# Two attention layers on one core: the value-times-output products of heads 20 to 31 as split products

**Profile.** How to read it: one execution, slowest core, us unless ns; L and a number is a source line. 1 busy time by engine, 2 the same in 40 slices (tenths; PEclk the granted TensorE clock), 3 DMA queues, 4 the chain that set the end, 5 groups by cost and what they waited for, 6 DMA issues and landing times.

```text
span 366.8 us, 6528 instructions
## 1 busy us (share of the span) xinstructions
PE 356.0 (97%) x2156; PEld 277.4 (76%) x2156; DVE 266.6 (73%) x437; ACT 205.2 (56%) x414; POOL 76.2 (21%) x154
## 2 busy tenths in 40 slices
PE   8999999999999999999999999999999999999996
PEld 7778878778876666666788889875567666779896
DVE  1796886985978887988873586557888898484451
ACT  3466676766777524444477777753544438654320
POOL 1040522513504115211110100000111142416000
PEclk9999999999999999999999999999999999999999
DMA  7990530530501514200011666601000000000001
GB/s 232 351 241 18 170 117 2 172 110 4 167 8 35 185 69 143 89 0 0 0 47 41 172 205 203 197 4 57 0 2 0 0 0 3 0 0 30 29 2 57
DMA packets 19896, 28.98 MB, mean 79 GB/s; under 512 B 6528, under 2 KB 15520, under 8 KB 19488
## 3 DMA queue, kind: packets, MB, share of 16 engines
q1 hardware_dynamic: 18784, 28.55, 24.8%
q10 hardware_dynamic: 1088, 0.12, 0.2%
HBM read 27.58 MB, written 1.08 MB: 78 GB/s over the span
## 4 chain that ended last, share of the span: by engine, by line
PE 75%; DVE 12%; ACT 4%; issue 3%; DMA 3%; POOL 2%; DVEq 0%; POOLq 0%; ACTq 0%
PE bank L1329 29%; PE s_banks L1329 21%; PE s_banks L1334 4%; PE s_banks L1335 4%; PE s_banks L1336 4%; PE bank L1397 3%; PE bank L1657 2%; PE bank L1335 2%; PE bank L1336 2%; PE bank L1334 2%; DMA BQ<-key_terms 2%; DVE mx L1141 1%; DVE sm L1150 1%; DVE sx L1137 1%; DMA key_terms<-bq_stage 1%
## 5 line engine op out<-in xcount | busy, mean ns | idle before, releaser
L1329 PE MATMUL bank<-VW,pT 128*128 128x256 f32 (+1 forms) x256 | 59.7, 385 | 2.7 <-ACT pT L767 1.6
L1329 PE MATMUL s_banks<-AC,hT 128*128 (+1 forms) x124 | 56.2, 594 | 0.5 <-ACT hT L665 0.5
L1329 PEld LDWEIGHTS bank<-VW,pT 128*128 128x128 f32 x256 | 47.2, 190 | 12.5 <-issue 2.8
L1329 PEld LDWEIGHTS s_banks<-AC,hT 128*128 128x128 f32 x124 | 23.1, 190 | 23.1 <-issue 21.7
L443 POOL TENSOR_TENSOR ve<-mv,eps 128x1 f32<-128x1 f32 x20 | 4.0, 199 | 158.7 <-DVE mv L907 158.7
L1329 PE MATMUL s_banks<-ctxT,ring 128*128 128x256 f32 x144 | 35.1, 384 | 0.0
L1329 PE MATMUL bank<-ring,vT 128*128 128x256 f32 x128 | 33.0, 382 | 0.5
L1329 PEld LDWEIGHTS s_banks<-ctxT,ring 128*128 128x128 f32 x144 | 26.2, 190 | 5.0 <-issue 2.0
L956 DVE TENSOR_TENSOR scores_sb<-s_banks,mask 128x1024 f32<-128x1024 f32 x16 | 19.5, 1220 | 12.5 <-PE s_banks L1329 12.5
L761 ACT ACTIVATE pxm<-pxm,rs 128x64 f32<-128x64 f32 x56 | 14.9, 337 | 23.4 <-DVE rs L1152 23.4
L767 ACT COPY pT<-bank 128x512 f32<-128x512 f32 x32 | 17.4, 588 | 18.5 <-PE bank L1657 18.4
(11 more groups left out here) (168 smaller groups left out, 810.0 us busy)
## 6 DMA issues: line engine op xcount, KB each, us to landing
ring<-in_heads_dram SPq DMA_DIRECT2D x20, 512.0 KB, 3.5
ring<-in_heads_dram SPq DMA_DIRECT2D x24, 256.0 KB, 3.0
BQ<-key_terms SPq DMA_DIRECT2D x8, 512.0 KB, 3.8
fc<-in_fc_dram SPq DMA_DIRECT2D x2, 1024.0 KB, 6.5
X<-in_x_tok_dram SPq DMA_DIRECT2D x1, 1024.0 KB, 10.5
out_dram<-X SPq DMA_DIRECT2D x8, 128.0 KB, 1.9
xT<-in_xT_dram SPq DMA_DIRECT2D x1, 768.0 KB, 11.6
rows<-in_rows_dram SPq DMA_DIRECT2D x4, 128.0 KB, 8.1
```

The lines of the kernel that those rows point to most:

```text
L1329: return nc.tensor.matmul(out, lhsT, rhs, start=(k == 0), stop=(k == n - 1), **kw)
```

**Old kernel.**

| what | before |
|---|---|
| median of 3 runs, us | 368.23 (368.19 to 369.16) |
| profiled execution, us | 368.62 |
| its span, us | 366.8 |
| TensorE matmul busy | 356.0 us, 97% |
| VectorE busy | 266.6 us, 73% |
| ScalarE busy | 205.2 us, 56% |
| 205 to 245 us: TensorE / VectorE / ScalarE busy, us | 40.00 / 25.35 / 27.86 |
| TensorE clock, every slice | 9 (90% or more of full speed) |

**Computes.**

```python
kh = (kv_in @ wk + bk)            # 4 batches x 64 rows, 128 columns per head
vh = (kv_in @ wv + bv)
logits  = einsum(qh, kh) / sqrt(128)     # one more key: bias_k
weights = softmax(logits)
ctx = einsum(weights, vh)                # one more value: bias_v
out = ctx @ wo + bo
```

**Change tried.** VW of heads 20 to 31 becomes a split product (`vw3`). For it ScalarE casts the output weights of a head to a high part (`out_high`), VectorE takes their low part (`out_low`), vT is written as its high part, and VectorE takes vT's low part from PSUM (`values_low`). The second weight subtraction of a pair (`low`) stands after these. ScalarE's and TensorE's loops over the pairs are written out, and on ScalarE `first_exp` of the second layer stands after the last two AC copies.

```diff
@@ -181,6 +181,8 @@
         fc2h, fc2l = over("fc2h", [P, FC, D], "scores_sb", DC * F), over("fc2l", [P, FC, D], "kT0")
 
         wh, wl = (over(n, [P, SLOTS // 2, 2, 2, D], where) for n, where in (("wh", "xT"), ("wl", "mask")))
+        woh, wol = (over(n, [P, 2, D], "pT0", HP * P + i * 2 * D) for i, n in enumerate(("woh", "wol")))
+        vTh, vTl = over("vTh", [P, SLOTS, CK], "vT"), over("vTl", [P, 2, CK], "rows")
         ctxTh, ctxTl = over("ctxTh", [P, DC, CK], "z0"), over("ctxTl", [P, DC, CK], "o0_0")
 
         hTm = [z[:].rearrange("p (c t) -> p c t", c=DC) for z in (z0, z1)]
@@ -297,6 +299,7 @@
             sem(n) for n in ("hTm_mm", "hTm_out", "g_mm", "g_out", "y_mm", "y_done"))
         xb2_done = sem("xb2_done")
         kv_in = [sem(f"kv_in{w}") for w in range(SLOTS)]
+        v_lo, wo_hi, wo_lo = (sem(n) for n in ("v_lo", "wo_hi", "wo_lo"))
         ctx_hi, ctx_lo, w_hi, w_lo = (sem(n) for n in ("ctx_hi", "ctx_lo", "w_hi", "w_lo"))
         fc_hi, fc_lo, hTm_hi, hTm_lo, g_hi, g_lo = (
             sem(n) for n in ("fc_hi", "fc_lo", "hTm_hi", "hTm_lo", "g_hi", "g_lo"))
@@ -629,8 +632,9 @@
             def vT_copies(h, w, layer=0):
 
                 act.wait_ge(vT_mm, h + 2)
+                to = vTh if layer == 1 and h >= SPLIT_FROM else vT
                 for j in range(2):
-                    nc.scalar.activation(vT[:, w + j], vT_ps(layer, w + j), ACT.Identity,
+                    nc.scalar.activation(to[:, w + j], vT_ps(layer, w + j), ACT.Identity,
                                          bias=kv_cols[:, C_V, bass.ds(h + j, 1)]).then_inc(vT_out, 1)
 
             def ac_copy(h, hh, w, layer=0):
@@ -833,17 +837,28 @@
                 if not last:
                     vw_odd(h, hp, w, 1)
                     kT_copies(h + 2, after, 1)
+                if not last and h + 2 >= SPLIT_FROM:
+                    out_high(h + 2, after)
                 if high:
                     high(h + SLOTS, w)
                 ac_copy(h + 1, bass.ds(2 * at + 1, 1), w + 1, 1)
                 if not last:
                     vw_odd(h + 1, hp, w + 1, 1)
                     vT_copies(h + 2, after, 1)
+                    if h + 2 >= SPLIT_FROM:
+                        out_high(h + 3, after + 1)
                 if high:
                     high(h + SLOTS + 1, w + 1)
                 if last:
+                    first_exp(1)
                     for j in range(2):
                         vw_odd(h + j, hp, w + j, 1)
+
+            def out_high(h, w):
+
+                act.wait_ge(w_in[w], (h - w) * 4 + 16)
+                act.wait_ge(vw_mm, h - 1)
+                nc.scalar.copy(woh[:, w % 2], ring[w][:, W_O:]).then_inc(wo_hi, 1)
 
             def high(h, w):
 
@@ -855,12 +870,11 @@
             act.wait_ge(o_mm, TILES)
             nc.scalar.copy(ctxTh[:], ctxT[:]).then_inc(ctx_hi, 1)
             fc_high(3)
-            with act.Fori(SLOTS, LAYERS * SLOTS - 1) as r:
+            for r in range(SLOTS, LAYERS * SLOTS - 1):
                 for k in range(2):
                     pair1(2 * r + k, 2 * r + k - HP, 2 * k, high=high, group=r if k else None)
             pair1(LAYERS * HP - 2, HP - 2, 0)
             bqk_copy(LAYERS * B - 1, 1)
-            first_exp(1)
             pair1(LAYERS * HP - 1, HP - 1, 2, last=True)
             attention(1)
 
@@ -1248,14 +1262,33 @@
                 nc.vector.tensor_tensor(wl[:, w // 2, w % 2], kv_of(ring[w]), wh[:, w // 2, w % 2].bitcast(F32),
                                         ALU.subtract).then_inc(w_lo, 1)
 
+            def out_low(h, w):
+
+                dve.wait_ge(wo_hi, h - SPLIT_FROM + 1)
+                nc.vector.tensor_tensor(wol[:, w % 2], ring[w][:, W_O:], woh[:, w % 2].bitcast(F32), ALU.subtract)\
+                    .then_inc(wo_lo, 1)
+
+            def values_low(h, w):
+
+                for j in range(2):
+                    dve.wait_ge(vT_out, h + j + 1)
+                    nc.vector.scalar_tensor_tensor(vTl[:, j], vT_ps(1, w + j), kv_cols[:, C_V, h + j:h + j + 1],
+                                                   vTh[:, w + j].bitcast(F32), ALU.add, ALU.subtract).then_inc(v_lo, 1)
+
             def pair1(k, at, w, split=True):
 
                 h, hp = 2 * k, bass.ds(at, 1)
                 for j in range(2):
                     bias_v_add(h + j, w + j, 1)
                     vw_even(h + j, hp, w + j, 1)
-                    if split:
-                        low(h + SLOTS + j, w + j)
+                    if j == 0 and split:
+                        low(h + SLOTS, w)
+                    if h + 2 >= SPLIT_FROM:
+                        out_low(h + 2 + j, (w + 2) % SLOTS + j)
+                if h + 2 >= SPLIT_FROM:
+                    values_low(h + 2, (w + 2) % SLOTS)
+                if split:
+                    low(h + SLOTS + 1, w + 1)
 
             dve.wait_ge(hcols2_in, 16)
             dve.wait_ge(ctx_hi, 1)
@@ -1465,6 +1498,8 @@
             def vals3(h, w):
 
                 pe.wait_ge(vT_out, h - w % 2)
+                if h - w % 2 > SPLIT_FROM:
+                    pe.wait_ge(v_lo, h - w % 2 - SPLIT_FROM)
                 for c in range(DC):
                     at = slice(c * K, (c + 1) * K)
                     last = mm3(vT_ps(1, w), (wh[:, w // 2, w % 2, 1, at], wl[:, w // 2, w % 2, 1, at]),
@@ -1512,6 +1547,18 @@
                 for pair_of in range(2):
                     at = slice(pair_of * P, (pair_of + 1) * P)
                     last = mm(vw_ps(layer, w)[:, pair_of], vT[:, w, at], ring[w][:, W_O:], skip_group_check=True)
+                last.then_inc(vw_mm, 1)
+
+            def vw3(h, w):
+
+                pe.wait_ge(wo_lo, h - SPLIT_FROM + 1)
+                pe.wait_ge(v_lo, h - SPLIT_FROM + 1)
+                pe.wait_ge(vw_even_out, h - 1)
+                pe.wait_ge(vw_odd_out, h - 1)
+                for pair_of in range(2):
+                    at = slice(pair_of * P, (pair_of + 1) * P)
+                    last = mm3(vw_ps(1, w)[:, pair_of], (vTh[:, w, at], vTl[:, w % 2, at]), (woh[:, w % 2], wol[:, w % 2]),
+                               skip_group_check=True)
                 last.then_inc(vw_mm, 1)
 
             def hT_turn(ps, n, p):
@@ -1775,7 +1822,10 @@
                 for j in range(2):
                     if layer and j:
                         pe.wait_ge(half_sx, 2)
-                    vw(heads - 2 + j, SLOTS - 2 + j, 1 if layer else 2)
+                    if layer:
+                        vw3(heads - 2 + j, SLOTS - 2 + j)
+                    else:
+                        vw(heads - 2 + j, SLOTS - 2 + j, 2)
                 if layer:
                     first_scores(layer, 1)
                 pe.wait_ge(half_pm, 2 * layer + 1)
@@ -1792,6 +1842,7 @@
             def pair1(k, w, ahead=False, last=False, split=True, group=None):
 
                 h, after = 2 * k, (w + 2) % SLOTS
+                vw_of = vw3 if h >= SPLIT_FROM else partial(vw, layer=1)
                 keys_of, vals_of = (keys3, vals3) if split else (partial(keys, layer=1), partial(vals, layer=1))
                 if last:
                     for j in range(2):
@@ -1801,13 +1852,13 @@
                     bqk(group, 1)
                 ac(h, w, 1)
                 keys_of(h + 2, after)
-                vw(h, w, 1)
+                vw_of(h, w)
                 if ahead:
                     first_scores(1, 0)
                 keys_of(h + 3, after + 1)
                 ac(h + 1, w + 1, 1)
                 vals_of(h + 2, after)
-                vw(h + 1, w + 1, 1)
+                vw_of(h + 1, w + 1)
                 vals_of(h + 3, after + 1)
                 if ahead:
                     bqk(group, 1)
@@ -1817,7 +1868,7 @@
             pe.wait_ge(hT_out, DC * (TILES + 2))
             pair1(HP, 0, split=False)
             pe.wait_ge(ctx_lo, 1)
-            with pe.Fori(SLOTS, LAYERS * SLOTS - 2) as r:
+            for r in range(SLOTS, LAYERS * SLOTS - 2):
                 for k in range(1, 3):
                     pair1(2 * r + k, 2 * (k % 2), group=r if k == 1 else None)
             pair1(LAYERS * HP - 3, 2, group=LAYERS * B - 2)
```

**Outcome.** The kernel now needs 0.66% more time.

The kernel after takes 370.96 us (370.41 to 371.3) against 368.23 us before: a ratio of 1.0066, 95% interval 1.0051 to 1.0081, which is 1.9 to 3.0 us slower. Its profiled execution took 370.41 us, with a span of 368.6 us.

A forecast was written before the change was run, and what follows sets the result against it. TensorE was taken as nearly gapless, but bound at pair borders by the ScalarE and VectorE chain before the key products. Pair losses net of the saving, plus +0.4 at the border: +3 us less a little slack, 371.0 us, range 368.4 to 372.8.

The forecast's parts named there:

- A short wait in the trace before marked a path without slack: Between value products and the next pair's second key products: the 0.22 us wait already binds; the subtraction ends 0.9 us later.
- VW would wait for the low part of vT, by about 0.7 us: VW behind a pair's value products: due at 224.49, it would wait for vT's low part until about 225.2.
- Pairs without the bias product lose 0.8 us, the pair with first scores 0.7: Borders of pairs: the longer chain costs +0.8 us in each of two pairs, +0.7 with first scores, net of the saving.
- Pairs with the bias product lose 0.3 us each: Two pairs with the bias product: it hides most of the longer chain, leaving +0.3 us each, net of the saving.
- The last border, where the attention begins behind the last low parts, loses 0.4 us: Last border: the first softmax half, begun at 244.69, queues behind the low parts; part of that shows, about +0.4 us.
- The split products save about 1.6 us over twelve heads: VW products: fewer switches between the two kinds of product save 0.1 to 0.2 us a head, about 1.6 us.
- a little slack: Whole sum: taken off the +3 us to reach 371.0 us, with no size or place given.

**Why the prediction was right, and where it was not.**

The kernel became 2.73 us slower (370.96 against 368.23 us; 371.0 us was forecast) because the casts and low parts that the split product needs stand in series between the end of one pair's value products and the VW and key products of the next. Casting the output weights of each pair's second head ahead of the vT copies, with all work kept, took 1.6 us of the 2.7 back (369.35 us). The written-out loops and the moved exponential alone measured 368.29 us, as the kernel before, so they are not the cause. Making all the parts but multiplying in plain float32 measured 372.0 us, so the split product is not the cause either.

Step by step:

- *A short wait in the trace before marked a path without slack.* Right. TensorE had waited 0.22 us there for the low part of the next weights, behind a vT copy, a cast and a subtraction. The new operations went into that path, and the start of the key products, counted from the AC load before it, moved from 2.53 to 3.35 us, +0.82 us, where +0.9 was forecast (the forecast's own times for the subtraction, from 224.70 to near 225.7, make 1.0).
- *VW would wait for the low part of vT, by about 0.7 us.* Right: TensorE waited 0.72 to 0.73 us ahead of the split VW in three pairs.
- *Pairs without the bias product lose 0.8 us, the pair with first scores 0.7.* The mechanism held, with smaller sizes: +0.69 and +0.63, and +0.59 us (0.50 counted by TensorE's own loads).
- *Pairs with the bias product lose 0.3 us each.* This step failed. They lost nothing (0.00 and -0.02 us). The bias product covers the longer path up to waits of 0.18 and 0.20 us ahead of the key products, which in the first of these pairs start 2.57 us behind the AC load where 2.34 stood before. The split VW of the same pair make these 0.23 us good: behind each of them the next group's loads follow 0.1 us sooner, and the second VW is 0.04 us shorter, about 0.25 us together. After the change all four pairs, with and without the bias product, take 7.03 to 7.08 us: the path sets the pace, and the bias product costs no time.
- *The last border, where the attention begins behind the last low parts, loses 0.4 us.* Mis-sized: 0.63 us. The first softmax half started 2.29 us behind the vT copies where it had started with them; a wait of 1.72 us for key terms in the second half went away and hid the larger part. With the last two heads left plain the border was as short as before, and the kernel took 370.34 us.
- *The split products save about 1.6 us over twelve heads.* The price of one product was right, the sum was not. With the cast moved ahead, TensorE waited for no other engine in the pairs with the bias product, and they took 6.79 us where 7.06 stood before: about 0.13 us a head, as estimated. But putting the plain product back while keeping everything else cost only 0.87 us over the ten heads in pairs, and nothing at the border: mostly one product a pair. Between the two waits a shorter product gave nothing: with either kind of product the second key products started 3.35 us behind the AC load.

The terms as forecast add to 3.3 us; a little slack, for which no row was named, brought that to the 2.8 us of the forecast. The trace shows 2.52 us in their place: 1.9 us in the pairs, where 2.9 was forecast, and 0.63 us at the border, where 0.4 was. So the direction and the path were reasoned, but that the time came out within 0.1 us was luck: the errors partly cancelled.

**What to carry to other kernels.**

Splitting an operand that is produced late puts its low part on the path from producer to consumer (its high part was free here: the copies of vT took 0.84 us with and without the rounding). Price that path operation by operation, since here neither engine on it was full (VectorE 31.44, ScalarE 29.95 of 40 us busy). Casts of operands that arrive early, as these weights did, belong ahead of the late operand's copies in the same queue: that one move was worth 1.6 us here. A wait of only 0.2 us in the trace before marked the path that set the pace: made 0.82 us longer, it cost a pair 0.63 to 0.69 us, and nothing where a bias product in the same pair took up the slack.

**What the runs showed of the hardware that was not expected.**

Halving the width does not halve a VectorE subtraction. The 128x512 one took 688 ns, the 128x256 one 423 ns on average, where 0.35 us had been put down. The group rows of the kernel after, 205 to 245 us (busy us, mean ns):

```profile
L1262 DVE TENSOR_TENSOR wl<-ring,wh 128x512 fp32r<-128x512 f32 x10 | 6.9, 688 | 3.7 <-ACT wh L867 3.7
...
L1268 DVE TENSOR_TENSOR wol<-ring,woh 128x256 fp32r<-128x256 f32 x11 | 4.7, 423 | 4.6 <-ACT woh L861 4.6
```

The Trainium skill, "VectorE: DVE Perf Modes", section "The TRN2 errata — SBUF-src ops pay a fixed extra latency per instruction", gives (N + 151) / 0.96 ns for a float32 `tensor_tensor` add of N columns: 691 ns for 512 and, an estimate by the same formula, 424 ns for 256. The trace agrees for these subtractions. In a full queue the next operation starts before the end of the one in front: the vT low parts began 0.34 us after the start of the 0.43 us subtraction.

A product of three matmuls on split operands is hardly cheaper than one in plain float32. With no wait in between, TensorE went from VW to the key products in 0.72 us in the kernel after:

```profile
221.56 0.19 PEld L1367 LDWEIGHTS bank<-woh,vTh 128*128 128x128 f32 x1
...
222.28 0.19 PEld L1367 LDWEIGHTS s_banks<-ctxTh,wh 128*128 128x128 f32 x1
```

and in 0.76 us with the plain product, in the run that made the parts but did not use them:

```profile
222.55 0.74 PEld L1362 LDWEIGHTS bank<-ring,vTh 128*128 128x128 f32 x4
...
223.31 0.19 PEld L1367 LDWEIGHTS s_banks<-ctxTh,wh 128*128 128x128 f32 x1
223.53 0.19 PEld L1368 LDWEIGHTS s_banks<-ctxTh,wl 128*128 128x128 f32 x1
```

Behind the plain product the first split load also takes 0.22 us to the next, against 0.12 us within a split group; that change of kind is the larger part of what the split product saves. The Trainium skill, "FP8 and Floating Point Precision", section "TensorE Precision Notes", says that true float32 takes four passes through the array. By that three of four passes would take 0.57 us of the 0.76 (an estimate from that page); the measured 0.72 us decides.
